# Nine unread TensorE products in two waits of the last sequence of a decoder layer's first stage

## Chip, cores and metric

One core of one Trainium2 chip. The metric is the device time of one execution in microseconds; before the change the median of three runs was 762.29 us (762.16, 762.29 and 770.15).

## Reference

A decoder layer on x of shape (8, 256, 256), all in float32. The change touches only TensorE's program of the first of three stages.

```python
x = x + attn(layernorm(x))          # gated linear attention, 16 heads, per sequence of 256 tokens
x = x + mlstm(layernorm(x), ctx, ctx)   # 8 heads, gates from q, k, v; relative rows rpe[hops] (256 x 256 gathers)
x = x + ffn(layernorm(x))           # 8 experts, top 2

# attn, cut:
Q, K, V = x @ Wq.T, x @ Wk.T, x @ Wv.T
g = clip(sigmoid(x_heads @ gw.T), 1e-6)
Gc = exp(clip(cumsum(log(g)), -30, 30)) + 1e-6
R = silu(K @ sw.T)
S = cumsum(K V^T * R / Gc) * Gc
out = (Q . S) @ Wo.T
# mlstm, cut:
ig, fg = concat(q, k, v) @ igate_w.T + b, concat(q, k, v) @ fgate_w.T + b
k_hop = einsum(q, rpe[hops])        # every query row against its own 256 gathered rows
```

## The kernel before

The first stage runs over the eight sequences b = 0 to 7, one after the other, 256 tokens each as two tiles of 128; the loop on TensorE interleaves sequence b + 1's projections, sequence b's scores and values and sequence b - 1's projection and gates. In the last sequence (b = 7) there is no next one, so TensorE's turn consists of `values(7, n)`, `queries_turned(6)` and `gates(6)` with gaps in between: `values(7, 2)` waits for the masked state and masked scores of VectorE, `queries_turned(6)` for the normalised rows. Behind the stage TensorE goes through 129 pairs of gathered rows: it transposes a pair (`turn_pair`) and multiplies it with the queries (`products`); GpSimd gathers the rows by indirect DMA, and a gather into a used buffer waits for the semaphore `turned`, which TensorE raises. `keep_going` is a float32 product that nobody reads; it stands already at the start of the kernel and in the pairs that follow the last sequence. The gates of sequences 0 to 6 go through bank 5, those of the last through bank 3; VectorE raises `gate_r` when it has read them.

Of the kernel before, what the change touches and what calls it, by code (L numbers as in the profile page):

```python
# [16 lines left out]
B, S, D = 8, 256, 256  # L17
# [97 lines left out]
def build(nc, x_d, ctx_d, ctxr_d, idx_d, cst_d, wqT_d, wkT_d, wvT_d, woT_d, wk_d, gw_d, sw_d, wg_d, gb_d,  # L115
          rpe_d, lnw_d, lnb_d, rng_d, rnb_d, rw_d, rb_d, lg_d, lb_d, w1_d, b1_d, w2_d, b2_d, out_d):
    ctx = ExitStack()
    with ctx:
# [4 lines left out]
        def sem(name):  # L123
            h = stage[0].enter_context(nc.semaphore(name))
            if stage[0] is early:
                done_with.append(h)
            return h
# [16 lines left out]
        def sb(name, shape, dt=F32):  # L144
            return ctx.enter_context(nc.sbuf_tensor(name, shape, dt))


        cst = sb("cst", [P, C_W])
# [46 lines left out]
        def bank(k, *shape):  # L195
            n = int(np.prod(shape))
            a = psum[k][:, 0:n]
            if len(shape) == 1:
                return a
            names = [f"d{j}" for j in range(len(shape))]  # L200
            return a.rearrange(f"p ({' '.join(names)}) -> p {' '.join(names)}", **dict(zip(names, shape)))
# [68 lines left out]
        out_full, x1_r, gate_full, gate_r = sem("out_full"), sem("x1_r"), sem("gate_full"), sem("gate_r")  # L270
# [154 lines left out]
        def tokens_tensor(pe):  # L425

            def keep_going(n, z, k):
                pe.matmul(bank(k, 512)[:, 0:n], z[:, 0:P], z[:, 0:n], start=True, stop=True)
# [8 lines left out]
            def fold_weights():  # L437
                pe.wait_ge(ld_wk, 16)
                pe.wait_ge(w_ready, 1)
                for k in range(KC):  # L440
                    for o in range(KC):
                        mm = pe.matmul(bank(0, 512)[:, k * HA + o * HC:k * HA + (o + 1) * HC],
                                       wkN[:, o, k * P:(k + 1) * P], swb, start=True, stop=True)
                mm.then_inc(w_full, 1)
                pe.wait_ge(w_ready, 2)
# [7 lines left out]
            def tokens_turned(b):  # L453
                pe.wait_ge(xn_r, b + 1)
                if b >= 3:
                    pe.wait_ge(gate_r, b - 2)
                turn(bank(5, KC, S), xna, xt_full)

            def context_turned(b):
                pe.wait_ge(cx_ld, 16 * (b + 1))  # L460
                pe.wait_ge(cl_r, min(b + 2, B))
                turn(bank(7, KC, S), cx, ct_full)
# [6 lines left out]
            def value(b, c):  # L469
                if b == 0 and c == 0:  # L470
                    pe.wait_ge(ld_wv, 16)
                if c == 0:
                    pe.wait_ge(xt_r, b + 1)
                else:
                    pe.wait_ge(v_r, 2 * b + 1)
                o = bank(5, 512)[:, 0:D + 2 * HA]
                for k in range(KC):
                    mm = pe.matmul(o, xnT[:, k, c * P:(c + 1) * P], wvx[:, k, :],  # L478
                                   start=(k == 0), stop=(k == KC - 1))
                mm.then_inc(v_full, 1)  # L480

            def feature(b, o, w, done):
                for j in range(KC):
                    for k in range(KC):
                        mm = pe.matmul(o[:, j, :], w[:, k, j * P:(j + 1) * P], xnT[:, k, :],  # L485
                                       start=(k == 0), stop=(k == KC - 1))
                mm.then_inc(done, 1)

            def query(b):
                pe.wait_ge(v_r, 2 * b + 2)  # L490
                if b == 0:
                    pe.wait_ge(ld_wq, 16)
                feature(b, bank(5, KC, S), wqT, q_full)
# [23 lines left out]
            def score(b, c):  # L517
                if c == 0:
                    pe.wait_ge(q_r, b + 1)
                    pe.wait_ge(k_r, b + 1)  # L520
                if b + c >= 1:
                    pe.wait_ge(am_r, NU * b + 2 * c)
                for j in range(KC):
                    for g in range(4):
                        r = slice(32 * g, 32 * g + 32)
                        mm = pe.matmul(bank(g, KC, 2, P)[:, j], kT[r, j, c * P:(c + 1) * P],  # L526
                                       qm[r, :, j, c * P:(c + 1) * P], start=True, stop=True)
                mm.then_inc(s_full, 1)
# [11 lines left out]
            def values(b, n):  # L540
                c, j = n // 2, n % 2
                o = bank(4, KC, S)[:, j, c * P:(c + 1) * P]
                if n == 0 and b >= 1:
                    pe.wait_ge(att_r, b)
                if n == 2:
                    pe.wait_ge(sm_r, b + 1)
                if c == 1:
                    pe.matmul(o, sm[:, j, :], ql[b % 2][:, j, :], start=True, stop=False, skip_group_check=True)
                pe.wait_ge(am_r, NU * b + n + 1)
                for half in range(2):  # L550
                    for hh in range(4):
                        mm = pe.matmul(o[32 * hh:32 * hh + 32], v2[c][:, j * HC + 2 * hh + half, :],  # L552
                                       am[n % 2][:, hh, half, :], start=(c == 0 and half == 0), stop=(half == 1),
                                       skip_group_check=True)
                mm.then_inc(av_d, 1)
# [44 lines left out]
            for b in range(-1, B + 1):  # L600
                new, now, old = b + 1 < B, 0 <= b < B, b >= 1
                if new:
                    tokens_turned(b + 1)
                if b < 0:
                    keep_going(256, nil, 6)
                    fold_weights()
                    keep_going(256, nil, 6)
                if now and b >= 1:
                    score(b, 0)
                if new:  # L610
                    value(b + 1, 0)
                if b < 0:
                    keep_going(256, nil, 6)
                if old:
                    context_turned(b - 1)
                if b == B:
                    turn_pair(pe, 0)
                if old:
                    project(b - 1)
                if b == B:  # L620
                    for q in range(1, NTURNED - 1):
                        if q == NTURNED - 2:
                            keep_going(512, cst, 5)
                        turn_pair(pe, q)
                if new:
                    value(b + 1, 1)
                if b < 0:
                    keep_going(256, nil, 6)
                if now:
                    state(b)  # L630
                    score(b, 1)
                    values(b, 0)
                    gates_feat(b)
                    values(b, 1)
                if new:
                    query(b + 1)
                if now:
                    values(b, 2)
                if new:
                    key(b + 1)  # L640
                if b < 0:
                    keep_going(256, nil, 6)
                    score(0, 0)
                if old:
                    queries_turned(b - 1)
                if b == B:
                    turn_pair(pe, NTURNED - 1)
                    keep_going(256, cst, 5)
                if now:
                    values(b, 3)  # L650
                if new:
                    key_tokens(b + 1)
                if b < 0:
                    keep_going(256, nil, 6)
                if old:
                    gates(b - 1)
                if new:
                    cum(b + 1)
# [358 lines left out]
        def turn_pair(pe, q):  # L1017
            n0 = 2 * q
            landed, _, count = gathered(n0)
            pe.wait_ge(landed, count)  # L1020
            last = [p for p in range(q) if turn_bank(p) == turn_bank(q)]
            if last:

                pe.wait_ge(pet_r[last[-1] % 2], last[-1] // 2 + 1)
            elif turn_bank(q) == 3:
                pe.wait_ge(ex_r, 1)
            o = bank(turn_bank(q), 2, KC, P)
            for n in tiles(q):
                src = rows_of(n)
                for j in range(KC):  # L1030
                    mm = pe.transpose(o[:, n % 2, j, :], src[:, j * P:(j + 1) * P], ident)  # L1031
            mm.then_inc(turned, 1)
# [1187 lines left out]
```

## Time and profile before

| what | value |
|---|---|
| median of three runs | 762.29 us |
| profiled execution, its own time | 764.67 us |
| span of its profile | 762.9 us |
| TensorE busy in the span | 726.0 us (95%) |
| VectorE, ScalarE, GpSimd busy | 396.3, 361.6, 436.6 us |
| mean granted TensorE clock | 0.982 |
| gathers of rows by indirect DMA, GpSimd, line 332 | 193 into one buffer, 977 ns each on GpSimd |

The span is cut into 40 slices of 19.07 us. The granted clock in the page, in tenths of full speed, is 7 in the first slice, 8 in the nineteenth (343 to 362 us) and 9 (90% or more) in all others. The last sequence's turn on TensorE lies at about 150 to 164 us, the pairs of gathered rows from there to about 357 us. In the timeline, the bracket behind a line is the time for which the engine stood idle before it and what ended that. A float32 product shows as two records on TensorE, and the last record's end is drawn somewhat beyond the start of the next group, since matmuls are pipelined.

### The profile page before, as it was taken

To read this page: it belongs to the slowest core of one execution; us is meant where nothing else is said; L and a number is where in the kernel's file an instruction comes from. 1 tells how busy PE (TensorE), PEld (TensorE's weight loads), DVE (VectorE), ACT (ScalarE), POOL (GpSimd) and SP (SyncE) were. 2 spreads that over 40 slices of the span, in tenths; PEclk is the share of its full clock that TensorE was granted. 3 is DMA by queue.
4 is the path that set the end of the run, shared out by engine and by line. 5 is a ranking of instruction groups with operands and counts; after the bars stand their busy time and mean duration, and the time that the engine had idled before them with its cause. 6 is when DMAs were issued, how large, how long until landed. Compare 5 with 4: busy or idle time off the path is not lost.

```text
span 762.9 us, 17129 instructions
## 1 busy us (share of the span) xinstructions
PE 726.0 (95%) x5862; PEld 655.6 (86%) x5863; DVE 396.3 (52%) x1002; ACT 361.6 (47%) x936; POOL 436.6 (57%) x508
## 2 busy tenths in 40 slices
PE   7999999979999999888999989999999999999995
PEld 5677877759999999887888867999999999999994
DVE  2566777675756443333899995333433333333331
ACT  1444434444766444335888645534344344344441
POOL 6577777776777777774766211344444444444443
PEclk7999999999999999998999999999999999999999
DMA  9334444443333363562997996112222222222221
GB/s 293 100 104 130 141 133 125 137 129 97 93 97 105 108 212 98 148 197 70 265 254 210 275 352 237 31 34 34 38 37 34 34 36 40 34 34 38 38 34 21
DMA packets 75812, 88.29 MB, mean 116 GB/s; under 512 B 11952, under 2 KB 66032, under 8 KB 75632
## 3 DMA queue, kind: packets, MB, share of 16 engines
q0 software_dynamic: 19824, 43.93, 23.8%
q1 hardware_dynamic: 52256, 40.11, 18.0%
q10 hardware_dynamic: 3680, 3.54, 1.4%
q8 instruction: 34, 0.56, 0.3%
q14 instruction: 18, 0.15, 0.1%
HBM read 75.82 MB, written 11.73 MB: 115 GB/s over the span
## 4 chain that ended last, share of the span: by engine, by line
PE 39%; issue 26%; POOL 19%; DVE 7%; DMA 4%; ACT 3%; POOLq 1%; DVEq 0%; ACTq 0%
PE ps L2040 10%; POOL out L1681 8%; POOL G L1660 5%; PE ps L1031 5%; PE ps L485 4%; POOL G L332 3%; DMA G<-in_rpe,hopi 2%; PE ps L552 2%; PE ps L478 2%; PE ps L526 2%; PE ps L1277 2%; DMA out<-G,slots 1%; PE ps L450 1%; PE ps L576 1%; ACT G L1376 1%
## 5 line engine op out<-in xcount | busy, mean ns | idle before, releaser
L332 POOL DMA_INDIRECT G<-in_rpe,hopi x193 | 188.6, 977 | 63.4 <-issue 51.8
L1799 ACT ACTIVATE G<-ps,U 128x128 f32<-128x128 f32 x312 | 84.7, 382 | 161.4 <-PE ps L1734 161.4
L1734 PEld LDWEIGHTS ps<-G,QT 128*128 128x128 f32 x1248 | 145.3, 192 | 1.9
L1734 PE MATMUL ps<-G,QT 128*128 128x128 f32 x1248 | 145.6, 275 | 0.0
L1742 PE MATMUL ps<-G 128*128 x624 | 141.3, 380 | 1.3 <-DVE G L1976 1.3
L1742 PEld LDWEIGHTS ps<-G 128*128 128x128 f32 x624 | 115.8, 191 | 15.5 <-issue 1.7
L2040 PE MATMUL ps<-U,PET 128*128 128x128 f32 (+3 forms) x768 | 102.3, 278 | 0.0
L2040 PEld LDWEIGHTS ps<-U,PET 128*128 128x128 f32 x768 | 96.0, 197 | 0.1
L979 DVE COPY PET<-ps 128x512 f32<-128x512 f32 x64 | 44.2, 691 | 89.9 <-PE ps L1031 88.2
L1681 POOL DMA_INDIRECT out<-G,slots x39 | 68.8, 1763 | 23.7 <-issue 23.7
L2083 ACT ACTIVATE PET<-ps 128x512 f32<-128x512 f32 (+1 forms) x63 | 37.4, 594 | 89.6 <-PE ps L1031 86.1
L1031 PE MATMUL ps<-cst,G 128*128 128x128 f32 x386 | 60.5, 280 | 7.2 <-DMA G<-in_rpe,hopi 7.2
L1660 POOL DMA_INDIRECT G<-hidden_rows,slots x39 | 40.3, 1033 | 45.0 <-DVE slots L1926 24.4
L1686 POOL TENSOR_TENSOR U<-cst 128x1 f32<-128x1 f32 x39 | 7.3, 188 | 90.5 <-DMA out<-G,slots 90.5
L1946 DVE TENSOR_SCALAR G<-ps,U 128x128 f32<-128x128 f32 x78 | 28.4, 406 | 54.1 <-PE ps L1723 54.1
L677 ACT ACTIVATE U<-ps 128x512 f32<-128x512 f32 (+2 forms) x56 | 28.6, 511 | 54.3 <-PE ps L478 28.6
L1031 PEld LDWEIGHTS ps<-cst,G 128*128 128x128 f32 x386 | 46.8, 150 | 8.0 <-DMA G<-in_rpe,hopi 8.0
L332 POOL DMA_INDIRECT U<-in_rpe,hopi x38 | 37.3, 981 | 16.9 <-issue 8.8
L810 DVE TENSOR_TENSOR U<-ps,cst 128x1024 f32<-128x1024 f32 x32 | 38.3, 1219 | 12.4 <-PE ps L552 8.1
L1784 ACT ACTIVATE QT<-U 128x1024 f32 x39 | 43.1, 1108 | 1.7 <-DVE slots L1926 1.7
L1277 PE MATMUL ps<-PET,G 128*128 128x99 f32 x256 | 39.2, 274 | 4.9 <-ACT G L1387 4.3
L1934 DVE TENSOR_SCALAR QT<-U 128x1024 f32 x39 | 27.2, 697 | 31.6 <-issue 31.6
(240 smaller groups left out, 1223.3 us busy)
## 6 DMA issues: line engine op xcount, KB each, us to landing
G<-run_max SPq DMA_DIRECT2D x16, 512.0 KB, 7.7
U<-in_w SPq DMA_DIRECT2D x16, 512.0 KB, 7.5
G<-in_w SPq DMA_DIRECT2D x8, 1024.0 KB, 13.0
G<-in_rpe,hopi POOLq DMA_INDIRECT x193, 2.8
U<-in_ctx SPq DMA_DIRECT2D x8, 256.0 KB, 2.8
tokens_kept<-X SPq DMA_DIRECT2D x8, 256.0 KB, 2.4
X<-tokens_kept SPq DMA_DIRECT2D x1, 2048.0 KB, 12.2
hidden_rows<-QT ACTq DMA_DIRECT2D x8, 256.0 KB, 7.2
```

Source lines behind the costliest of these rows:

```text
L332: pool.indirect_dma_start(out=dst, out_offset=None, in_=rpe_d, in_offset=bass.IndirectOffsetOnAxis(ap=hopi[:, n:n + 1], axis=0)) \
L810: nc.vector.tensor_tensor(am[n % 2], s, tri.unsqueeze(1).unsqueeze(1).to_broadcast([P, 4, 2, P]), ALU.mult).then_inc(am_r, 1)
L979: copy(PET[:, q % NPT, 0:w], bank(turn_bank(q), 512)[:, 0:w]).then_inc(pet_r[q % 2], 1)
L1031: mm = pe.transpose(o[:, n % 2, j, :], src[:, j * P:(j + 1) * P], ident)
L1277: pe.matmul(o, Dm[u % ND][:, hh, c * P:(c + 1) * P], v[0], start=True, stop=(c == 0), skip_group_check=True)
L1660: pool.indirect_dma_start(out=z_in[u], out_offset=None, in_=z_dram, in_offset=bass.IndirectOffsetOnAxis(ap=tokg[:, u:u + 1], axis=0)) \
L1681: pool.indirect_dma_start(out=out_d, out_offset=bass.IndirectOffsetOnAxis(ap=tok[:, u:u + 1], axis=0), in_=ysb[u], in_offset=None, bounds_ ...
L1734: mm = pe.matmul(bank(1 + 2 * u + c // 4, 4, P)[:, c % 4], w1c[u][:, k, c], hT[u][:, k, :], start=(k == 0), stop=(k == KC - 1))
L1742: mm = pe.matmul(bank(7, 2, D)[:, u], gel[u][:, c, :], w2s[:, one(e), c, :].rearrange("p o n -> p (o n)"), start=(c == 0), stop=(c == NI - 1))
L1784: nc.scalar.activation(w1c[u][:, 1], w1_of(e, 1), ACT.Copy) \
L1799: ins = nc.scalar.activation(gel[u][:, c, :], bank(1 + 2 * u + c // 4, 4, P)[:, c % 4], ACT.Gelu, bias=b1c[u][:, c:c + 1])
L2040: mm = pe.matmul(o, pet[:, n % 2, j, :], rhs, start=True, stop=True, skip_group_check=True)
```

## The change

In the turn of the last sequence, ahead of `values(7, 2)`, TensorE waits until VectorE has read the gates of the first six sequences (that frees bank 5) and then runs two unread products of 512 columns; behind `values(7, 2)` and ahead of `queries_turned(6)` it runs two more of 512 columns and one of 256. All write to bank 5.

```diff
                     values(b, 1)
                 if new:
                     query(b + 1)
+                if b == B - 1:
+                    pe.wait_ge(gate_r, B - 2)
+                    keep_going(512, cst, 5)
+                    keep_going(512, cst, 5)
                 if now:
                     values(b, 2)
+                if b == B - 1:
+                    keep_going(512, cst, 5)
+                    keep_going(512, cst, 5)
+                    keep_going(256, cst, 5)
                 if new:
                     key(b + 1)
                 if b < 0:
```

## Rows read from the trace of the kernel before

**Rows 1.** Timeline, TensorE, 144 to 178 us: start, length, group, idle before.
```profile
158.84 0.49 PE L548 MATMUL ps<-U 128*128 128x128 f32 x2 [0.59 <-DVE U L846]
...
160.62 0.66 PE L450 MATMUL ps<-cst,U 128*128 128x128 f32 x4 [0.71 <-DVE U L794]
...
173.60 0.60 PE L428 MATMUL ps<-cst 128*128 128x256 f32 x2
174.03 0.61 PE L593 MATMUL ps<-U 128*128 128x128 f32 x4
```

**Rows 2.** The chain that ended last, 110 to 440 us: start, length, what.
```profile
160.62 0.66 PE ps L450 x4
...
273.21 0.45 PE ps L1031 x4
273.71 1.22 issue
```

**Rows 3.** Busy time by stretch: PE, PEld, DVE, ACT, POOL, granted clock, DMA.
```profile
156.00:176.00 20.00, 16.14 (x166) 12.50 (x159) 13.10 (x34) 9.65 (x22) 14.19 (x14) 1.00 0.40 120
```

## The prediction

> Where the change acts, no engine is full: TensorE, VectorE and ScalarE hand short pieces to each other, and TensorE stands still twice, 0.59 us ahead of values(7, 2) and 0.71 us ahead of queries_turned(6) [rows 1]. The second of these groups is on the chain that ended last [rows 2], so what starts it later is paid.
>
> The price of the work added: the unread product of 256 columns that the kernel already has occupies TensorE from 173.60 to 174.03, 0.43 us, so one of 512 columns is about 0.86 us [rows 1]. Ahead of values(7, 2) stand 1.72 us in a gap of 0.59: 1.13 us late. Behind it stand 2.15 us in a gap of 0.71: another 1.44 us. Together 3.87 us of work in 1.30 us of idle, so queries_turned(6) starts about 2.6 us later, and with it gates(6), VectorE's and ScalarE's work behind them, and the last sequence's projection. The added wait on the gates is met long before and costs nothing.
>
> Is this given back later? From the stage's end to 273 us TensorE is the chain; then the chain goes over to gathers that wait for a buffer which TensorE frees [rows 2]. Both are released by TensorE, so the delay travels through them undiminished, unless some of the gathers' slack swallows a part.
>
> Is something gained? Unread products can keep the granted clock up, but it is 1.00 over all of this stretch already [rows 3], so there is nothing to win there. The lowered clock of the nineteenth slice lies 180 us later and hangs on waits for gathers; a shift of 2.6 us may move its cost by a microsecond or two either way.
>
> Sum: 762.3 + 2.6 = 764.9, less a little for what may be swallowed: 764.7 us. The strongest way to the other side: the two gaps start a fall of the clock in some executions, and without them, or with a shorter slow stretch at 343 us, the kernel ends at about 760 us. I give 764.7 us, range 761.8 to 768.0; faster by over 1% 0.04, within 1% 0.89, slower by over 1% 0.07.

## The result and the profile after

The change adds five unread products, two ahead of `values(7, 2)` and three behind it; the nine of the title counts them in units of 256 columns.

Over 42 runs each, the changed kernel took 766.21 us in the median (763.71 to 774.27) and the kernel before 762.27 us (759.0 to 771.5). The ratio is 1.0069 with a 95% interval of 1.0051 to 1.0087: slower by 0.7%, that is by 3.9 us between the medians and 5.3 us by the ratio. The single profiled execution of the changed kernel does not show this: its own time was 764.53 us and its span 762.7 us, while that of the kernel before had 764.67 and 762.9. So the spans cannot be compared whole; they have to be taken apart.

Ahead of the change the two traces are not level: the group `score(7, 1)` starts at 155.38 us before and at 154.77 us after. From the timeline of TensorE before (start, length, group, idle before):

```profile
155.38 1.15 PE L526 MATMUL ps<-U 32*128 32x256 f32 x16 [1.45 <-DVE U L810]
```

The same timeline after:

```profile
154.77 1.15 PE L526 MATMUL ps<-U 32*128 32x256 f32 x16 [1.46 <-DVE U L818]
...
157.58 1.98 PE L428 MATMUL ps<-cst 128*128 128x512 f32 x4
159.40 0.39 PE L548 MATMUL ps<-U 128*128 128x128 f32 x2
...
160.29 2.42 PE L428 MATMUL ps<-cst 128*128 128x512 f32 x6
162.54 0.60 PE L450 MATMUL ps<-cst,U 128*128 128x128 f32 x4
...
175.88 0.61 PE L593 MATMUL ps<-U 128*128 128x128 f32 x4
```

The waits of 0.59 and 0.71 us [rows 1] are gone; in their place stand 1.82 us (157.58 to 159.40) and 2.25 us (160.29 to 162.54) of unread products. Counted from `score(7, 1)`, `queries_turned(6)` began after 5.24 us before (160.62 - 155.38) and after 7.77 us now: 2.53 us later. `gates(7)` began after 18.65 us before (174.03 - 155.38) and after 21.11 us now: 2.46 us later. The granted clock is 1.00 in this stretch in both [rows 3]; after (columns as there):

```profile
156.00:176.00 20.00, 17.52 (x148) 12.28 (x141) 12.04 (x30) 9.64 (x22) 13.41 (x13) 1.00 0.37 107
```

The chain of work that ended last still goes over from TensorE to the gathers at the same place [rows 2]; after:

```profile
273.73 0.45 PE ps L1039 x4
274.18 0.06 issue
274.23 0.95 POOL G L332
```

The timeline of GpSimd shows that its gathers pace themselves from much earlier on. Before:

```profile
180.30 0.94 POOL L332 DMA_INDIRECT X<-in_rpe,hopi  x1 [2.61 <-PE ps L1031]
...
348.15 0.94 POOL L332 DMA_INDIRECT G<-in_rpe,hopi  x1 [0.30 <-issue]
```

and after:

```profile
182.14 0.94 POOL L332 DMA_INDIRECT X<-in_rpe,hopi  x1 [2.61 <-PE ps L1039]
...
350.12 0.95 POOL L332 DMA_INDIRECT G<-in_rpe,hopi  x1 [0.30 <-issue]
```

The gather at 180.30 us (182.14 after) is the last one that waits for TensorE for long, 2.61 us. All behind it, up to the last at 348.15 us (350.12 after), have about 0.30 us of idle ahead of them, whatever ended it: one unbroken run of 167.85 us before and 167.98 us after. TensorE lets this run begin 24.92 us behind `score(7, 1)` before and 27.37 us now, 2.45 us later.

From the start of `gates(7)` to the last gather it takes 174.12 us before and 174.24 us after: the gathers give nothing back. What hid the loss in this pair of traces stands directly behind: TensorE's granted clock, at half speed for a while in both, but for different lengths. Busy time by stretch (PE, PEld, DVE, ACT, POOL, granted clock, DMA), before:

```profile
345.00:350.00 5.00, 4.39 (x25) 4.23 (x26) 0.69 (x1) 0.87 (x3) 3.99 (x6) 0.68 0.37 106
350.00:355.00 5.00, 5.00 (x31) 5.00 (x31) 0.69 (x1) 1.50 (x4) 1.58 (x3) 0.63 0.04 16
```

and after:

```profile
345.00:350.00 5.00, 3.81 (x24) 3.81 (x25) 0.69 (x1) 0.99 (x3) 3.78 (x4) 0.76 0.37 107
350.00:355.00 5.00, 5.00 (x43) 5.00 (x43) 0.69 (x1) 2.21 (x6) 3.34 (x5) 0.90 0.19 52
```

Before, half speed lasted from about 346.8 to 353.7 us, after from about 347.4 to 351 us. The last pairs of rows ran faster for it: 31 matmul records in the second stretch before, 43 after. That gave back 1.81 us of the 2.46, by the table further below; another 0.31 us came back in the router's part and 0.61 us from the earlier start.

### The profile page after: what moved, and what is told of

The parts are those of the page before. It is cut to its first block, busy times and chain, and to the rows that moved or that the text cites. A ratio compares the mean times of both kernels' runs of the same rounds, so it can differ in the third digit from the quotient of the medians.

```text
span 762.7 us, 17149 instructions
## 1 busy us (share of the span) xinstructions
PE 728.0 (95%) x5872; PEld 655.6 (86%) x5873; DVE 396.3 (52%) x1002; ACT 361.6 (47%) x936; POOL 436.4 (57%) x508
## 4 chain that ended last, share of the span: by engine, by line
PE 39%; issue 27%; POOL 21%; DVE 6%; ACT 3%; DMA 3%; POOLq 1%; SPq 0%; DVEq 0%; ACTq 0%
PE ps L2048 9%; POOL out L1689 8%; POOL G L1668 5%; POOL G L332 5%; PE ps L1039 5%; PE ps L485 4%; PE ps L552 2%; PE ps L526 2%; PE ps L478 2%; PE ps L1285 2%; DMA out<-G,slots 1%; PE ps L576 1%; PE ps L450 1%; ACT G L1384 1%; DMA U<-in_sw 1%
```

## Experiments

Each ran in several rounds beside the kernel before on the same chip; the first four shared one set of runs of it (median 762.23 us, 18 runs), the last two another (761.92 us, 15 runs).

### The changed kernel again

> The changed kernel as it is, beside the others on the same chip. Theory A (delay): its 3.87 us of unread products have 1.30 us of idle to hide in, so the last sequence's end and every gather behind it come about 2.5 us later, and the rest of the measured 3.9 us (medians) is the granted clock, whose half-speed spells at about 327 and 347 us differ from run to run: 2.5 us longer at equal clock, 2.5 to 5 us in the median. Theory B (clock): the unread products themselves make low-clock spells more frequent, so that the delay is the smaller part and the mean granted clock of this kernel's runs is lower than that of the kernel before.

It took 766.99 us in the median (7 runs), ratio 1.0070 [1.0044, 1.0096]. `gates(7)` stood 21.13 us behind `score(7, 1)`, again 2.5 us more than before. The profiled execution had a span of 770.6 us, and shows where its extra time lies. Timeline of TensorE:

```profile
453.96 0.49 PE L1706 MATMUL ps<-PET,cst 128*128 128x128 f32 x2 [1.69 <-DVE PET L1835]
458.42 2.34 PE L1721 MATMUL ps<-G,QT 128*128 128x78 f32 x16 [0.73 <-DVE G L1888]
460.95 10.46 PE L1721 MATMUL ps<-G,QT 128*128 128x78 f32 x48 [0.19 <-DVE G L1888]
471.21 7.10 PE L1702 MATMUL ps<-X,cst 128*128 128x512 f32 x12
478.14 0.38 PE L1731 MATMUL ps<-cst,G 128*128 128x128 f32 x2
```

and busy time by stretch:

```profile
460.00:464.00 4.00, 3.81 (x22) 3.66 (x21) 3.81 (x9) 3.94 (x12) 0.00 (x0) 0.63 1.09 376
464.00:468.00 4.00, 4.00 (x20) 4.00 (x20) 1.71 (x4) 2.18 (x3) 0.00 (x0) 0.50 0.79 278
468.00:472.00 4.00, 4.00 (x18) 3.63 (x18) 0.37 (x3) 0.00 (x0) 0.00 (x0) 0.50 0.00 0
472.00:476.00 4.00, 4.00 (x8) 1.59 (x6) 1.56 (x4) 2.01 (x2) 2.67 (x2) 0.66 0.11 33
```

TensorE works through the router's matmuls without standing still, at half clock from 461 to about 475 us. The group of 48 records takes 10.46 us, where at full clock (timeline of the kernel before) it takes 5.77. The twelve records behind it are six unread products that both kernels have there; they take 6.93 us to the next group instead of 5.20, so 1.7 us of the spell's cost is paid in work that nobody reads:

```profile
459.44 5.77 PE L1713 MATMUL ps<-G,QT 128*128 128x78 f32 x48 [0.19 <-DVE G L1880]
465.05 5.36 PE L1694 MATMUL ps<-X,cst 128*128 128x512 f32 x12
470.25 0.38 PE L1723 MATMUL ps<-cst,G 128*128 128x128 f32 x2
```

Runs of 770 us and more are their own group in the list of times: in the changed kernel all of them have a mean granted clock of 0.980 or less, and all others 0.982 or more. They were 3 of 7 here and 14 of 42 in the first measurement of the changed kernel, and 5 of 42, 1 of 18 and 0 of 15 of the kernel before. The kernel before ends 2.5 us earlier by its delay alone, so its line should lie 2.5 us lower; it then has one run more (767.89 us). That these are all runs with the long spell at 461 us is inferred: it was seen in the two profiled executions that had one, this one and that of the doubled work below. Of theory B one half holds: low clock is more frequent in this kernel. That the products themselves cause it is not shown, and the delay of 2.5 us is the larger part of the 3.9 us between the medians.

### Products that fit in the gaps

```diff
-                    keep_going(512, cst, 5)
-                    keep_going(512, cst, 5)
+                    keep_going(256, cst, 5)
                 if now:
                     values(b, 2)
                 if b == B - 1:
-                    keep_going(512, cst, 5)
-                    keep_going(512, cst, 5)
                     keep_going(256, cst, 5)
```

> One unread product of 256 columns in each of the two gaps, 0.43 us in 0.59 and 0.43 us in 0.71, instead of five products. Theory A: nothing is delayed, so the time is that of the kernel before within 0.5 us. Theory B: unread products here cost by themselves, so a part of the loss stays, 1 us or more.

It took 762.70 us in the median (12 runs), ratio 1.0000 [0.9977, 1.0024], and none of its runs was above 765 us. The timeline of TensorE has the products in the gaps and what follows on time:

```profile
157.70 0.70 PE L428 MATMUL ps<-cst 128*128 128x256 f32 x2
158.36 0.49 PE L548 MATMUL ps<-U 128*128 128x128 f32 x2
...
159.36 0.70 PE L428 MATMUL ps<-cst 128*128 128x256 f32 x2
160.14 0.66 PE L450 MATMUL ps<-cst,U 128*128 128x128 f32 x4
```

`score(7, 1)` started at 154.89 us here, so `queries_turned(6)` came 5.25 us behind it, against 5.24 before. The stage shows no cost of unread products that fit, and no gain. The times alone are less sharp: the interval allows 1.8 us either way, so it is the trace that speaks for theory A.

### Twice the work

```diff
-                    keep_going(512, cst, 5)
-                    keep_going(512, cst, 5)
+                    for _ in range(4):
+                        keep_going(512, cst, 5)
                 if now:
                     values(b, 2)
                 if b == B - 1:
-                    keep_going(512, cst, 5)
-                    keep_going(512, cst, 5)
-                    keep_going(256, cst, 5)
+                    for n in (512, 512, 512, 512, 512):
+                        keep_going(n, cst, 5)
```

> Four products of 512 columns ahead of values(7, 2) and five behind, 7.7 us in all in 1.30 us of idle. Theory A: 6.4 us later at the end of the stage and in the time at equal clock, 6.4 us above the kernel before. If gathers have slack that takes up a delay, the time grows by less than the stage's end; if the loss is mainly the clock's (theory B), it need not grow with the work at all.

```profile
158.07 3.70 PE L428 MATMUL ps<-cst 128*128 128x512 f32 x8
161.60 0.38 PE L548 MATMUL ps<-U 128*128 128x128 f32 x2
...
162.49 4.56 PE L428 MATMUL ps<-cst 128*128 128x512 f32 x10
166.89 0.60 PE L450 MATMUL ps<-cst,U 128*128 128x128 f32 x4
```

`score(7, 1)` was at 155.26 us, so `queries_turned(6)` came 11.63 us behind it, 6.4 us more than before, and `gates(7)` 24.98 us, 6.33 us more. The median of all six runs was 769.41 us, 7.2 us above the kernel before. The ratio was 1.0073 [1.0049, 1.0098]; the four runs that it rests on, without those of 776.69 and 778.05 us, (764.86 to 769.95) have a median of 768.57, 6.3 us above the kernel before. The delay grows with the work, and the time with the delay. The ratio lies no higher than that of the changed kernel because these four hold no run with the long spell, where the changed kernel's does.

### The delay without products

```diff
+                if b == B - 1:                       # TensorE, ahead of queries_turned(b - 1)
+                    pe.wait_ge(hold, 1)
...
+                if b == B - 1:                       # ScalarE, behind the copy of gcT
+                    act.wait_ge(gate_r, B - 2)
+                    for _ in range(7):
+                        link(nc.scalar.activation(bank(5, 512), cst[:, 0:512], ACT.Copy))
+                    nc.scalar.activation(bank(5, 512), cst[:, 0:512], ACT.Copy).then_inc(hold, 1)
```

> The kernel before with no added product: TensorE waits instead ahead of queries_turned(6) until ScalarE, idle there, has done eight copies of 128x512 from the constants to the free bank, each about 0.6 us from 158.3 us on, so until about 163.2 us; the delay is about 2.6 us, as in the change, but TensorE stands idle in it. Theory A: the time rises as in the changed kernel, about 2.5 us at equal clock. Theory B: the time rises by clearly less than in the changed kernel, or the clock falls in the longer gap and the time rises by more; the granted clock in the stretch tells.

It took 773.13 us in the median (6 runs), ratio 1.0128 [1.0097, 1.0159]. Timeline of TensorE:

```profile
163.23 1.11 PE L451 MATMUL ps<-cst,U 128*128 128x128 f32 x4 [3.39 <-ACT ps L756]
164.14 0.63 PE L549 MATMUL ps<-U 128*128 128x128 f32 x2
164.70 1.08 PE L553 MATMUL ps<-U 128*32 128x128 f32 x16
```

and busy time by stretch:

```profile
158.00:161.00 3.00, 1.26 (x26) 0.67 (x18) 2.50 (x5) 2.87 (x6) 2.39 (x3) 1.00 0.46 126
161.00:164.00 3.00, 0.77 (x4) 0.77 (x5) 0.00 (x0) 2.08 (x4) 0.95 (x1) 0.62 0.31 90
164.00:167.00 3.00, 3.00 (x26) 2.36 (x25) 0.00 (x0) 0.60 (x1) 0.91 (x1) 0.50 0.31 87
167.00:170.00 3.00, 2.98 (x20) 2.74 (x19) 0.86 (x4) 0.36 (x1) 0.66 (x2) 0.74 0.14 44
```

`queries_turned(6)` came 7.92 us behind `score(7, 1)`, 2.68 us more than before; this far the delay is that of the change. But in the 3.39 us of idle the clock fell to half, stayed there to about 169 us, and `gates(7)` came 23.76 us behind, 5.11 us more than before. This accounts for half of the 10.9 us in the median. The rest fits the long spell of 6.4 us: four of the six runs took 772.83 to 774.24 us at a mean granted clock of 0.976, the other two 766.41 and 767.93 us at 0.985 and 0.984. That the four had the spell at the router is inferred, as the profiled execution (767.93 us) had none there. So this run did not isolate the delay. It does show that a wait of that length costs more empty than filled, and that the gaps of 0.59 and 0.71 us of the kernel before are not such waits.

### Only the two products ahead of values(7, 2)

```diff
                 if now:
                     values(b, 2)
-                if b == B - 1:
-                    keep_going(512, cst, 5)
-                    keep_going(512, cst, 5)
-                    keep_going(256, cst, 5)
```

> Only the two products ahead of values(7, 2), none behind it. Theory A (every microsecond of unread work beyond the idle is paid): 1.72 us of work in 0.59 us of idle, values(7, 2) 1.13 us later; behind it the wait for VectorE's rows is still there and 0.71 us of idle takes a part of the delay, so that queries_turned(6) starts 0.4 us later and the time rises by about 0.4 us. Theory C (the products cost beyond the delay that they make): a rise of 1 us or more.

It took 762.61 us in the median (11 runs), ratio 1.0017 [1.0000, 1.0034].

```profile
157.99 1.98 PE L428 MATMUL ps<-cst 128*128 128x512 f32 x4
159.81 0.39 PE L548 MATMUL ps<-U 128*128 128x128 f32 x2
...
160.70 0.66 PE L450 MATMUL ps<-cst,U 128*128 128x128 f32 x4
```

`score(7, 1)` was at 155.18 us: `queries_turned(6)` came 5.52 us behind it, 0.28 us more than before, and `gates(7)` 18.92 us, 0.27 more. The second gap took up the rest of the delay. The interval of the times reaches from 0 to 2.6 us, so the times alone do not rule theory C out, but the trace has no cost beyond the delay; one run, 768.03 us at a mean granted clock of 0.980, may hold the long spell. Most of the change's loss is therefore in the three products behind `values(7, 2)`, which meet a gap that the first two have already used up: 2.53 - 0.28 = 2.25 us, the time that they take.

### The same delay at another place

```diff
                     turn_pair(pe, NTURNED - 1)
-                    keep_going(256, cst, 5)
+                    for n in (512, 512, 512, 256):
+                        keep_going(n, cst, 5)
```

This is the kernel before, without the products of the change.

> The kernel before, its two gaps left as they are, but three more unread products of 512 columns, about 2.6 us, beside the one of 256 that stands ahead of gates(7) at 174 us, where TensorE is busy on both sides. Theory A: the gates, the pairs and the gathers come 2.6 us later, and the time rises as in the changed kernel, by 2.5 us at equal clock, and runs with the long half-speed spell at about 461 us (6 us longer) come about as often as in the changed kernel, a third instead of a tenth. If place and not delay is what matters, the rise or the share of such runs differs.

It took 765.07 us in the median (5 runs), ratio 1.0042 [1.0029, 1.0056]: 3.15 us above the kernel before.

```profile
172.26 3.17 PE L428 MATMUL ps<-cst 128*128 128x512 f32 x8
175.27 0.61 PE L593 MATMUL ps<-U 128*128 128x128 f32 x4
```

`score(7, 1)` was at 154.06 us, so `gates(7)` came 21.21 us behind it, 2.56 us more than before. The same delay made elsewhere is paid as well; the interval, 2.2 to 4.3 us, holds the delay itself and the 3.4 us by which the changed kernel's median lies higher without its runs of 770 us and more. None of the five runs was above 766 us. With a share of a third, none in five comes about one time in eight, so this does not say that the share differs.

### All profiled executions, cut at the same points

Microseconds between the start of `score(7, 1)`, of `gates(7)`, of the last gather, of the router's first group behind its 1.7 us wait for VectorE (at 452.14 us before), of the first group that waits for VectorE behind the router's matmuls (at 471.81 us before), and the end.

| kernel | to gates(7) | to last gather | to router | through router | to the end | span |
|---|---|---|---|---|---|---|
| before | 18.65 | 174.12 | 103.99 | 19.67 | 291.09 | 762.9 |
| changed | 21.11 | 174.24 | 102.18 | 19.36 | 291.04 | 762.7 |
| changed, again | 21.13 | 174.12 | 103.69 | 25.75 | 290.89 | 770.6 |
| fits in the gaps | 18.66 | 174.09 | 102.05 | 19.36 | 291.25 | 760.3 |
| twice the work | 24.98 | 174.18 | 103.62 | 25.75 | 291.11 | 774.9 |
| empty wait | 23.76 | 174.18 | 102.44 | 19.37 | 291.04 | 766.1 |
| only the first two | 18.92 | 174.33 | 102.12 | 19.36 | 291.19 | 761.1 |
| delay at 172 us | 21.21 | 173.92 | 102.05 | 19.36 | 291.20 | 761.8 |

The first column follows the added work; the second is the same to 0.4 us in all; the third and fourth hold what half-speed spells cost in that one execution; the fifth is constant.

## Why the prediction was right, and where it fell short

The prediction gave 764.7 us with a range of 761.8 to 768.0, and no gain from the clock; the median was 766.21 us, 3.9 us above the kernel before. It had the sign and the main cause. It put too little on the clock behind it, and gave a reason for the delay's way through the gathers that the traces do not bear out.

1. Main cause, shown: unread products that last longer than the waits they stand in push TensorE's chain back. The prediction said 3.87 us of work against 1.30 us of idle, so 2.6 us of delay. The trace has TensorE's next group 2.53 us and the last sequence's gates 2.46 us later, counted from a group ahead of the change. With one product of 256 columns in each wait, which fits, the kernel took 762.70 us against 762.23 (ratio 1.0000 [0.9977, 1.0024]) and its stage was as long as before (18.66 against 18.65 us to the last gates). With twice the work the gates came 6.33 us later, and the four of its six runs that lie below 770 us took 6.3 us more in the median (all six: 7.2 us more). That the sum met the measured delay to 0.1 us is in part luck: the unread work took 4.07 us and not 3.87 (1.82 and 2.25 us), and the waits made room for 1.54 us of it (4.07 - 2.53) and not 1.30.

2. The step "the first gap's delay adds to the second's" holds, and shows where the loss sits. With only the two products ahead of the values, 1.13 us late by the sum, the second wait took up most of it: 0.28 us was left, and the time rose by 0.7 us (762.61 against 761.92), at the edge of noise (ratio 1.0017 [1.0000, 1.0034]). The three products behind the values then find a gap that is already used, and are paid in full: of the 2.53 us of delay they make 2.25 (2.53 - 0.28), and 2.25 us is what they last.

3. The step "the delay travels through the gathers undiminished" holds in its outcome: from the last gates to the last gather it took 173.9 to 174.3 us in eight profiled executions, whether the stage before ended on time or 6.3 us late. The reserve "a little may be swallowed", for which the forecast was put below its own sum, was not used. Its reason, that the gathers from 273 us on wait for buffers which TensorE frees, does not hold: behind the gather at 180.30 us, which waits 2.61 us for TensorE, GpSimd issues one after the other with about 0.30 us between them up to the last, 167.7 to 168.1 us in all eight executions. The delay gets through because TensorE lets this unbroken run begin 2.45 us later, and the run gives nothing back. A delay of 2.56 us made at 172 us, with the two waits left alone, was paid as well: 765.07 us, 3.15 us above the kernel before.

4. The step "there is nothing to win from the clock there" holds. TensorE's granted clock was 1.00 through the whole stretch before and after, and products that fit into the waits gained nothing that shows. What did bring it down was a much longer wait: held idle for 3.39 us in the same place, TensorE fell to half speed until about 169 us, and the gates came 5.1 us late instead of 2.5 (median 773.13 us, 10.9 above the kernel before). The Trainium skill (TensorE: Matmul & The Clock Gate, section "HAM oscillation — how this bites in real kernels") describes a matmul kernel whose engine falls to the half rate in its waits for DMA, tile after tile; this case's trace agrees for the wait of 3.39 us.

5. The term that was mis-sized is the clock further back. The prediction allowed it "a microsecond or two either way" at 343 us. That spell moves the time by up to 1.9 us (from the last gather to the router 102.05 us at the least, 103.99 in the kernel before), and it hid the loss in the first pair of traces, where the spans read 762.9 and 762.7. The larger one lies at 461 to 475 us, in the router's matmuls, which place the tokens with the experts: a half-speed spell there made that part take 25.75 us instead of 19.36, 6.4 us more; 1.7 us of it lie in six unread products that both kernels have there. Runs of 770 us and more, which match it in size, were 17 of 49 of the changed kernel and 6 of 75 of the kernel before (7 of 75 with a line 2.5 us lower). They raise the ratio, which says 5.3 us, more than the medians: leaving them out of the first measurement, the medians are 765.58 (28 runs) and 762.16 (37 runs), 3.4 us apart instead of 3.9, where the delay alone is 2.5. Among runs with a mean granted clock of 0.987 they are 764.51 (6 runs) and 761.86 (7 runs, of another session), 2.65 us apart, which is about the delay; but at 0.985 they are 765.97 (15 runs) and 762.34 (5 runs of that other session), 3.6 us apart. So the lowered clock accounts for the runs of 770 us, by inference from the two profiled ones; of what the delay leaves over in the others, about a microsecond, it may account for a part, and the rest is not placed.

6. Left open: why the changed kernel meets the long spell more often. The delay moves everything behind it by 2.5 us, and that may be all that it takes. But the kernel with the same delay made at 172 us had no such run in five, the one with twice the work had two in six (776.69 and 778.05 us), and the one held idle for 3.39 us had four in six (772.83 to 774.24 us, mean granted clock 0.976). No run isolates it.

## What to carry to other kernels

Work put into a wait of an engine on the chain was free here only up to about the length of that wait, and two waits behind each other were one budget: what the first lot overran, the second had lost. Look at the granted clock of the stretch before filling it; where it reads 1.00 with gaps of 0.6 to 0.7 us, as here, there was nothing to protect. And cut two traces at common points before comparing their spans: here the spans were equal (762.9 and 762.7 us) while the change cost 2.5 us, because a half-speed spell elsewhere happened to be shorter.

## What the hardware showed that was not expected

- The spells of half speed differ between executions of one kernel, and their price depends on where they fall. Half speed in the last pairs of gathered rows costs up to 1.9 us, in the router's matmuls 6.4 us (with spells of about 14 us), near 326 us (up to 331 in the delayed kernels) nothing that shows: all eight profiled executions had one there, and the time to the last gather was the same to 0.4 us. In all eight TensorE had stood idle for 3.78 to 4.34 us just ahead of it, waiting for gathered rows, so the gathers and not TensorE set the pace there. The Trainium skill (TensorE: Matmul & The Clock Gate, section "What's actually happening") says that the same kernel has a different number of slow matmuls at its start from run to run; the traces agree that the length of the early spell varies, though theirs begins behind a wait of over 2 us and not at the first matmul: the granted clock was at half from about 8.9 to 19.1 us in the kernel before and from about 9.7 to 16.5 us in the changed one.
- TensorE can stay at half speed while it is never idle in the records: from 461 to 475 us in the execution with a span of 770.6 us its busy time was full while the granted clock was half, and a group of 48 records took 10.46 us instead of 5.77.
- An empty wait of 3.39 us cost 2.5 us more at the end of the stage than the products of the change (23.76 against 21.11 us to the last gates, less 0.15 us for its longer delay), since the work behind it ran at half speed for a while.
